# Transformer layer on 8 cores: two feed-forward layers computed feature-major, with no transpose stages between the layers

### What is the reference?

```python
x = x + layernorm(attention(layernorm(x)))      # 32 heads, one shared K and V head, ALiBi, causal
# feed-forward part, k0, k1, k2 are boolean 4096 x 4096
def conn_dense(kernel, x):
    return x @ where(kernel, 1.0, -1.0)
def ei_dense(x, kernel, scale, p=0.8):          # features from 3277 on are multiplied by -4
    xx = concat([x[..., :3277], -p / (1 - p) * x[..., 3277:]])
    return scale * conn_dense(kernel, xx)
h = relu(s0 * conn_dense(k0, layernorm(x))) * 2.0
h = relu(ei_dense(h, k1, s1)) * 2.0
x = x + layernorm(ei_dense(h, k2, s2))
```

### What was edited?

P4a and P4b become `ffn_fm_phase`. It takes output features in 16 pairs of 128-feature chunks, with the weights as stationary operand and the activations, 512 tokens at a time, as moving one. The output has features on partitions and goes from `A` to `Bt` in P4a and from `Bt` to `A` in P4b; both P4T stages go. A weight group is 1024 input rows by 256 output columns, with 32 matmuls on it; there are 64 groups in a layer in place of 32. A pair uses 4 banks, and successive pairs use the two sets of 4 in turn. The factor -4 is put into the weights: VectorE makes three instructions of its one for the last group of 1024 input rows in P4b and P4c. Code that could load weights ahead of a stage is added, and is off (`_PF = False`).

```diff
+_PF = False
...
                             Wd = widths[n // 4]
-                            v.tensor_scalar(wst[:, n % 2, :, 0:Wd],
-                                            wst[:, n % 2, :, 0:Wd],
-                                            2.0, -1.0, ALU.mult, ALU.add
-                                            ).then_inc(sAF.sem, 1)
+                            w = wst[:, n % 2]
+                            if affine != "cs" or n % 4 < 3:
+                                i = v.tensor_scalar(w[:, :, 0:Wd], w[:, :, 0:Wd],
+                                                    2.0, -1.0, ALU.mult, ALU.add)
+                            else:
+                                v.tensor_scalar(w[:, 0:1, 0:Wd], w[:, 0:1, 0:Wd],
+                                                2.0, -1.0, ALU.mult, ALU.add)
+                                v.tensor_scalar(w[:, 1:2, 0:Wd], w[:, 1:2, 0:Wd],
+                                                cs[:, NCH:NCH + 1],
+                                                cs[:, NCH + 1:NCH + 2],
+                                                ALU.mult, ALU.add)
+                                i = v.tensor_scalar(w[:, 2:8, 0:Wd],
+                                                    w[:, 2:8, 0:Wd],
+                                                    -8.0, 4.0, ALU.mult, ALU.add)
+                            i.then_inc(sAF.sem, 1)
 
...
+        def arena_chunk(arena, c, w=HALF):
+            if arena is A:
+                return A[:, c, 0:w]
+            return Bt[:, c // 4, (c % 4) * HALF:(c % 4) * HALF + w]
+
+        def ffn_fm_phase(qh, layer, src_arena, dst_arena, colscale,
+                         pre_evac_wait=None, pf_in=None, pf_next=None):
             kh = k_h[layer]
             scol = (4, 5, 6)[layer]
             func = AF.Relu if layer < 2 else AF.Identity
-            spw = None
-            if layer == 0:
-                spn = sSP.n
-
-                def spw(e):
-                    e.wait_ge(sSP.sem, spn)
-
...
+            npair = 16
+            ngrp = 4 * npair
+            def wsrc(p, g):
+                return kh[g * 1024:(g + 1) * 1024,
+                          p * 256:(p + 1) * 256
+                          ].rearrange("(c p) n -> p c n", p=128)
+
+            with nc.Block() as blk:
+                @blk.gpsimd
+                def _(gp):
+                    for n in range(0 if pf_in is None else 2, ngrp):
+                        if n >= 2:
+                            gp.wait_ge(sTW.sem, bTW + n - 1)
+                        gp.dma_start(out=wst[:, n % 2, :, 0:256],
+                                     in_=wsrc(n // 4, n % 4)
+                                     ).then_inc(sWb[n % 2].sem, 16)
...
+                @blk.vector
+                def _(v):
+                    for n in range(ngrp):
+                        if pf_in is not None and n < 2:
+                            v.wait_ge((sPF0, sPF1)[n].sem, pf_in[n] + 16)
+                        else:
+                            v.wait_ge(sWb[n % 2].sem,
+                                      bWb[n % 2] + 16 * (n // 2 + 1))
+                        g = n % 4
+                        w = wst[:, n % 2]
+                        if (not colscale) or g < 3:
+                            i = v.tensor_scalar(w[:, :, 0:256], w[:, :, 0:256],
+                                                2.0, -1.0, ALU.mult, ALU.add)
+                        else:
+                            v.tensor_scalar(w[:, 0:1, 0:256], w[:, 0:1, 0:256],
+                                            2.0, -1.0, ALU.mult, ALU.add)
+                            v.tensor_scalar(w[:, 1:2, 0:256], w[:, 1:2, 0:256],
+                                            cs[:, NCH:NCH + 1],
+                                            cs[:, NCH + 1:NCH + 2],
+                                            ALU.mult, ALU.add)
+                            i = v.tensor_scalar(w[:, 2:8, 0:256],
+                                                w[:, 2:8, 0:256],
+                                                -8.0, 4.0, ALU.mult, ALU.add)
+                        i.then_inc(sAF.sem, 1)
+
+                @blk.tensor
+                def _(t):
+                    for p in range(npair):
+                        pbase = 4 * (p % 2)
+                        for g in range(4):
+                            n = p * 4 + g
+                            t.wait_ge(sAF.sem, bAF + n + 1)
+                            if g == 0 and p >= 2:
+                                t.wait_ge(sEV.sem, bE + 2 * (p - 1))
+                            for ii in range(8):
+                                i = g * 8 + ii
+                                for oc in range(2):
+                                    for sh in range(2):
+                                        mi = t.matmul(
+                                            pb[pbase + 2 * oc + sh][:, 0:512],
+                                            wst[:, n % 2, ii,
+                                                oc * 128:oc * 128 + 128],
+                                            arena_chunk(src_arena, i
+                                                        )[:, sh * 512:
+                                                          sh * 512 + 512],
+                                            start=(i == 0), stop=(i == 31))
+                            mi.then_inc(sTW.sem, 1)
+
+                @blk.scalar
+                def _(s):
+                    if pre_evac_wait is not None:
+                        pre_evac_wait(s)
+                    for p in range(npair):
+                        pbase = 4 * (p % 2)
+                        s.wait_ge(sTW.sem, bTW + 4 * (p + 1))
+                        for oc in range(2):
+                            dst = arena_chunk(dst_arena, 2 * p + oc)
+                            ps2 = pb[pbase + 2 * oc].ap()
+                            s.activation(dst[:, 0:512], ps2[:, 0:512], func,
+                                         scale=svec[:, scol:scol + 1])
+                            s.activation(dst[:, 512:1024],
+                                         pb[pbase + 2 * oc + 1][:, 0:512],
+                                         func, scale=svec[:, scol:scol + 1]
+                                         ).then_inc(sEV.sem, 1)
...
+        def phase_P4c(qh, pf_in=None, pf_next=None):
             def evac(e, sl, tl):
                 return e.activation(Bt[:, tl, sl * 512:(sl + 1) * 512],
-                                    pb[tl][:, 0:512], func,
-                                    scale=svec[:, scol:scol + 1])
-
-            slice_phase(8, widths, wsrc,
-                        lambda i, tl: A[:, i, tl * 128:(tl + 1) * 128],
-                        affine=True, evac_engine="s", evac_fn=evac,
-                        pre_evac_wait=spw)
+                                    pb[tl][:, 0:512], AF.Identity,
+                                    scale=svec[:, 6:7])
+
+            return slice_phase(8, [512] * 8, p4_wsrc(2),
+                               lambda i, tl: A[:, i, tl * 128:(tl + 1) * 128],
+                               affine="cs", evac_engine="s", evac_fn=evac,
+                               pf_in=pf_in, pf_next=pf_next)
 
...
-                phase_P4(qh, 0)
...
-                phase_P4T(qh)
...
-                phase_P4(qh, 1)
...
-                phase_P4T(qh)
...
-                phase_P4(qh, 2)
...
+            spn = sSP.n
+
+            def spw(e, spn=spn):
+                e.wait_ge(sSP.sem, spn)
+
+            pf = ffn_fm_phase(qh, 0, A, Bt, colscale=False,
+                              pre_evac_wait=spw, pf_in=pf,
+                              pf_next=(p4b_w if _PF else None))
+            if qh == 0:
+                tap_dump("h0T", Bt[:, :, :].rearrange("p t n -> p (t n)"))
+            pf = ffn_fm_phase(qh, 1, Bt, A, colscale=True,
+                              pf_in=pf, pf_next=(p4c_w if _PF else None))
+            if qh == 0:
+                tap_dump("h1T", A[:, :, :].rearrange("p c n -> p (c n)"))
+            phase_P4c(qh, pf_in=pf, pf_next=None)
...
+    cs = np.concatenate([cs, 2.0 * cs[:, 25:26], -cs[:, 25:26]],
+                        axis=1).astype(np.float32)
```

More of the change, by code:

```diff
@@ L97, in build_program @@
     tri_h = nc.dram_tensor("tri", [128, 128], F32, kind="ExternalInput").ap()
-    cs_h = nc.dram_tensor("cs", [128, NCH], F32, kind="ExternalInput").ap()
+    cs_h = nc.dram_tensor("cs", [128, NCH + 2], F32, kind="ExternalInput").ap()
     eb_h = nc.dram_tensor("ebias", [128, EB_TAB.shape[1]], F32,
@@ L133, in build_program @@
     tri = sbt("tri_sb", [128, 128], F32)
-    cs = sbt("cs_sb", [128, NCH], F32)
+    cs = sbt("cs_sb", [128, NCH + 2], F32)
     eb = sbt("eb_sb", [128, EB_TAB.shape[1]], F32)
@@ L148, in build_program @@
     sW1 = Sem("sW1")
+    sPF0 = Sem("sPF0")
+    sPF1 = Sem("sPF1")
     sAF = Sem("sAF")
@@ L293, in phase_P0, with emit_pf @@
             sEV.n = bE + 4 * NT
-        def slice_phase(n_slices, widths, wsrc, lhsT_get, affine,
```

(214 more changed lines are left out.)

### What does the profiler show before the change?

The page is one execution under the profiler, slowest core; times in us unless marked ns, Lnnn a source line. Parts: engine busy times, 40 slices in busy tenths (PEclk is TensorE's granted clock), DMA queues, the critical chain, the costliest instruction groups (busy, mean ns, idle before and its releaser), DMA issues. The chain is left out here.

```text
span 7727.5 us, 70285 instructions; the slowest of 8 cores (7705.4 to 7727.5 us)
## 1 busy us (share of the span) xinstructions
PE 5745.9 (74%) x26915; PEld 2651.2 (34%) x27410; DVE 1751.3 (23%) x2071; ACT 1709.6 (22%) x3454; POOL 287.0 (4%) x332
## 2 busy tenths in 40 slices
PE   2997556981698997991299767778981797997990
PEld 1443223440344443440144312333430343443440
DVE  3013553015201101003300124441115101001004
ACT  3003431004100000003300487662005100000103
POOL 0000000000000000000000000000000000000000
PEclk9998778995898997996599888889995897997995
DMA  3441002442231231323344100002442222231233
GB/s 100 77 73 26 1 1 39 74 73 98 76 77 44 71 77 44 77 72 124 114 74 74 28 1 1 1 1 45 75 82 98 71 72 49 71 77 44 71 77 130
DMA packets 358295, 478.96 MB, mean 62 GB/s; under 512 B 7507, under 2 KB 343508, under 8 KB 347732
## 3 DMA queue, kind: packets, MB, share of 16 engines
q0 software_dynamic: 341120, 339.76, 22.2%
q1 hardware_dynamic: 16852, 134.67, 4.8%
HBM read 461.82 MB, written 50.33 MB: 66 GB/s over the span
## 5 line engine op out<-in xcount | busy, mean ns | idle before, releaser
L340 PE MATMUL pb<-wst,A 128*128 128x512 bf16 (+1 forms) x20582 | 4493.4, 378 | 208.5 <-DVE wst L318 56.4
L340 PEld LDWEIGHTS pb<-wst,A 128*128 128x128 bf16 x20992 | 2054.7, 98 | 2645.2 <-issue 258.2
L537 ACT ACTIVATE PTs<-pb,eb_sb 128x64 bf16<-128x64 f32 (+4 forms) x2720 | 939.9, 594 | 591.7 <-PE pb L477 424.5
L318 DVE TENSOR_SCALAR wst<-wst 128x4096 bf16<-128x4096 bf16 x192 | 235.6, 1227 | 2419.7 <-DMA wst<-k 2419.7
L671 ACT ACTIVATE Bt<-pb,svec 128x512 bf16<-128x512 f32 x384 | 227.4, 703 | 2172.8 <-PE pb L340 2172.7
L477 PE MATMUL pb<-QT,KT 128*128 128x512 bf16 (+3 forms) x1231 | 483.1, 412 | 288.6 <-DVE QT L498 287.9
L443 PE MATMUL pb<-PTs,on 128*128 128x512 bf16 (+3 forms) x1257 | 488.4, 389 | 240.7 <-ACT PTs L537 228.1
L448 PE MATMUL pb<-PTs,Vb 128*128 128x512 bf16 (+1 forms) x1267 | 492.6, 390 | 19.4 <-ACT PTs L537 18.8
L513 DVE RECIPROCAL DR<-pb 128x512 f32<-128x512 f32 x128 | 429.8, 3358 | 168.6 <-PE pb L448 168.6
L642 PE MATMUL pb<-idt,ln 128*128 128x128 bf16 x512 | 64.7, 305 | 470.3 <-ACT ln L630 425.1
L285 PE MATMUL pb<-idt,ln 128*128 128x128 bf16 x512 | 64.6, 305 | 418.2 <-ACT ln L273 372.9
(11 more groups left out here) (51 smaller groups left out, 1500.5 us busy)
## 6 DMA issues: line engine op xcount, KB each, us to landing
wst<-k POOLq DMA_DIRECT2D x192, 1024.0 KB, 5.8
xf<-x SPq DMA_DIRECT2D x32, 2048.0 KB
wst<-wqkv POOLq DMA_DIRECT2D x64, 1024.0 KB, 8.2
wst<-wo POOLq DMA_DIRECT2D x64, 1024.0 KB, 8.2
out<-oh SPq DMA_DIRECT2D x32, 1024.0 KB, 6.3
x1sp<-Bt SPq DMA_DIRECT2D x16, 1024.0 KB, 4.8
ln<-x1sp SPq DMA_DIRECT2D x32, 512.0 KB, 4.5
wst<-wqkv POOLq DMA_DIRECT2D x8, 512.0 KB, 5.7
```

Of the source, the lines that this page charges most:

```text
L318: v.tensor_scalar(wst[:, n % 2, :, 0:Wd], wst[:, n % 2, :, 0:Wd], 2.0, -1.0, ALU.mult, ALU.add).then_inc(sAF.sem, 1)
L340: mi = t.matmul(pb[tl][:, 0:Wd], lhsT_get(i, tl), wst[:, n % 2, ii, 0:Wd], start=(i == 0), stop=(i == 31))
L537: i = s.activation(PTs[:, j % 4, off:off + w], pb[4 + j % 3][:, off:off + w], AF.Exp, bias=eb[:, col:col + 1])
```

### What were the times without the change?

| what | value |
|---|---|
| time, median of 3 | 7892.88 us (7729.05 to 7926.44) |
| time of the profiled execution | 7729.05 us |
| its span, slowest core | 7727.5 us (the other cores 7705.4 to 7727.5) |
| granted TensorE clock, mean of the span | 0.87 |
| TensorE busy | 5745.9 us, 74% of the span |
| VectorE, ScalarE busy | 1751.3 us, 1709.6 us |
| transposes of P4T (L691): busy, idle just before | 129.3 us, 142.9 us |
| eviction of one bank in P4 (L671), mean | 703 ns |
| feed-forward weight transfers, 1024 KB each | 192, median 5.8 us from issue to landing |
| QKV weight transfers of 512 KB | 8, median 5.7 us from issue to landing |

### What happened to the run time?

Faster: a run takes 4.1% less time than it did.

| | before | after |
|---|---|---|
| profiled execution | 7729.05 us | 7416.72 us |
| its span, slowest core | 7727.5 us | 7415.2 us |
| granted TensorE clock, mean | 0.87 | 0.88 to 0.89 |
| median of 12 runs (lowest to highest) | 7888.78 us (7729.05 to 8026.66) | 7773.15 us (7416.72 to 7957.41) |
| ratio, disturbed runs left out | | 0.9588 (95% interval 0.9476 to 0.97) |

In many executions, of this kernel and of every other here, the four cores of one die or of both ran at a lower granted clock, which lifts the medians; all that follows compares executions, dies or stretches free of that. Five executions of the kernel before took 7728.26 to 7732.99 us, among them 7729.05 and 7729.86, and two of the kernel after 7416.72 and 7417.43 us: 312 us less.

A forecast was written before the change was run, and what follows sets the result against it. TensorE was taken to bound the feed-forward layers, with the transpose stages wholly on the path. About 305 us off, less 20 us for late groups, nets 285 us: from 7729.05 us to 7445 us, range 7390 to 7640.

The forecast's parts named there:

- four transpose stages: The P4T stages between feed-forward layers, 66 us each and all on the path that sets the end: 264 us off.
- waits for an evicted bank: TensorE's wait at each new slice, 15.9 us in two layers, goes with two sets of banks: about 32 us off.
- last evictions, 4 banks for 8: After a layer's last slice 4 banks are evicted in place of 8: some 2.5 us a layer, 10 in all.
- first weights of a layer: TensorE's wait of 9.7 us at the start of a stage stays, so nothing comes off for it.
- groups that come late: In the changed layers the refill, 5.9 to 6.7 us against 7, fits by little; 20 us added for late weights.
- The strongest way to a slower kernel: Transfers of 1024 short rows take 7.5 us; 256 groups cost over 1.2 us each: 7760 us; chance of slower 0.02.
- refill against the time of a group: In the changed layers, transfer 5.2 to 6.0 us plus VectorE's 0.65, 5.9 to 6.7 together, must fit in 7 us.
- the old mean wait of 1.1 us would only return: Rival for one set of banks: each pair boundary costs about 1.1 us, 66 us in all, about 7483 us; no chance given.

### Why was the prediction right?

**What bounded the time.** The prediction was that TensorE sets the time of the feed-forward layers, that the transpose stages between them stand wholly on the path that sets the end, and that taking them away is the gain. This is shown. With both stages of each half put back into the new kernel, as work that nothing reads, it took 7671.37 us in place of 7416.72: 255 us of the gain of 312 us. With them taken out of the old kernel, that took 7476.75 us in place of 7728.26: 251.5 us. The main cause of the measured outcome is that four stages of 64 us each, in which TensorE and VectorE took turns over one PSUM bank at half clock, are gone. The layers themselves do the same 2048 matmuls of 512 columns as before.

**The terms of the sum.**

| term | predicted | measured |
|---|---|---|
| four transpose stages | 264 us | 255.6 and 257.3 us in the four stretches, by putting back and by taking out |
| waits for an evicted bank | 32 us | 31 us (47.0 us over six layers before, 15.6 over two after) |
| last evictions, 4 banks for 8 | 10 us | 9 us (4.74 against 2.42 us, four times) |
| first weights of a layer | 0 | about 9 us |
| groups that come late | -20 us | 0 |
| not named | 0 | about 7 us |
| net | 285 us | 312 us |

The window of 66 us from which the prediction read a stage ran into the wait for the next layer's first weights, which is there without the stage too. From its first transpose to the next layer's first weight transfer a stage took 64.6 us, and that is what it is worth.

**What was mis-sized.** The prediction took 5.2 to 6.0 us for a transfer of half the size, hardly less than the 6.0 us of a whole one and with no row for it, found that the refill (transfer and VectorE's conversion) fits by little in the time of a group, and took 20 us off for late groups. The transfer took 4.0 us, the refill 4.7 in place of 5.9 to 6.7, and no group was late. The same shorter transfer, with VectorE's instruction of 0.69 us in place of 1.23, is the 9 us at the layer starts, which were forecast to stay as they were. These two make 29 us, and the forecast fell short by 27: that the rest is so small is luck, for the stages were put 7 to 8 us too high and another 7 us of the gain are in no term. The way in which a size was read was at fault: the two sizes in the profile of the kernel before (8.2 and 5.7 us for QKV weights of 1024 and 512 KB) already said that half the bytes land in 0.70 of the time, which makes 4.0 of 5.8 us.

**The other side.** The strongest way to a slower kernel was that the weights come late. It needed a refill of more than 7 us, with 7.5 us for the transfer alone, for which the prediction had no row; at 4.7 us the refill was far from it. But the fear was of the right thing. With groups of half the width again the kernel took 7789.09 us, all the gain lost: 305 us in some 330 waits for weights, and 66 us in TensorE's longer busy time. The prediction's test of it, refill against the time of a group, was too kind, though: the hand-over from the last matmul to the next issue, 0.7 us, belongs in the loop as well.

**Unpredicted but needed.** The prediction counted the two sets of banks as the end of an old wait, 32 us. They are more: with one set of 4 banks the new kernel took 204 to 208 us longer, 165.3 us of it in 60 waits for the evictions and some 33 us in matmuls that ran slower behind the gaps, for a pair ends twice as often as a slice did, and all its banks are held. That the old mean wait of 1.1 us would only return, which would give 7483 us, fell at 7619.2 us.

### What carries over to other kernels?

A stage in which two engines take turns over one buffer, between barriers as here, costs its whole length, and between two products it can be removed by choosing, layer by layer, which operand is stationary: weights as the stationary operand give the output with features on partitions, as the next layer wants it, for the same number of matmuls. Before making weight groups smaller, add up the loop through one buffer, issue, landing, conversion, matmuls and hand-over, and compare it with the time of the matmuls on as many groups as there are buffers; take the landing from a transfer of that size. Finer tiles end more often, so give them a second set of banks with them.

### What did the runs show of the hardware?

The landing of a feed-forward weight transfer of 1024 rows got shorter with its bytes, though its rows stayed as many: 5.4 to 5.8 us at 1024 KB, 4.0 at 512 KB, 3.3 at 256 KB, of which 0.87 us are the issue. It did not halve with them: drawn on from the two smaller sizes, as an estimate, 2.6 us are left at no bytes at all. The Trainium skill, "DMA: Bandwidth & Descriptors", Anatomy of one DMA, gives 2.0 us plus the bytes at 436 GB/s for a transfer issued from GpSimd; as an estimate that is 4.4, 3.2 and 2.6 us for the three sizes, and with the 0.87 us of the issue row, which is added here and not on the page, 5.3, 4.1 and 3.5: for these transfers the trace agrees to within 0.5 us. For the QKV weights it does not: 8.2 us at 1024 KB and 5.7 at 512 KB.

The same short gap did not always have the same effect on the clock. With one set of banks a gap of 2.67 us was followed in one place by 16 matmuls in 3.4 us at a clock of 1.00, and in another by 9 at 0.56. Windows of the kernel before, 3.4 us each, show it too: right after the gap of 2.21 us at the first new slice of P4b, and then, in the second fence, after the same gap in P4a of either half.

```profile
2589.60:2593.00 3.40, 3.40 (x9) 1.19 (x10) 0.00 (x0) 3.40 (x7) 0.00 (x0) 0.52 1.21 304
```

```profile
2059.60:2063.00 3.40, 3.40 (x17) 1.55 (x16) 0.50 (x1) 2.65 (x5) 0.00 (x0) 1.00 0.81 192
6096.30:6099.70 3.40, 3.40 (x18) 1.55 (x16) 1.23 (x1) 0.52 (x1) 0.00 (x0) 1.00 0.01 3
```

In the first TensorE ran at 0.52, its 1.2 GHz level, with 9 matmuls done; in the others at 1.00, 2.4 GHz, with 17 and 18. At the start of P4a in the kernel after, behind a gap of 6.76 us, the window from 2002 to 2007 us shows 0.50, and that from 2007 to 2012 us 0.97. What decides between the two was not tested.
